# Reordering VectorE's work in a feed-forward pair, moving weight splits one batch sooner and the adapters' downward product behind a pair's first product

### What is the reference?

```python
# x, ctx: (32 batches, 128 rows, 1024), float32; 32 query heads, 8 key/value heads of 32
def xattn(query, ctx):                     # Wq, bq, Wk, bk, Wv, bv, Wo, bo
    Q, K, V = query @ Wq + bq, ctx @ Wk + bk, ctx @ Wv + bv
    ...                                    # reshape to heads; 4 query heads share one key/value head
    w = softmax(einsum('bhgqd,bhkd->bhgqk', Q, K) / sqrt(32), axis=-1)
    y = einsum('bhgqk,bhkd->bhgqd', w, V)
    ...                                    # back to (batch, row, 1024)
    return y @ Wo + bo

def ffn(x):                                # weight (1024, 1024), bias; 3 adapters of rank 16
    y = einsum('bsd,od->bso', x, weight) + bias
    A, B = lora_A[adapter_idx], lora_B[adapter_idx]      # one adapter for each batch
    lo = einsum('bsr,bor->bso', einsum('bsd,brd->bsr', x, A), B)
    return y + where(use_lora, lo, 0)

x = x + tanh(g_xattn) * xattn(layernorm(x), ctx)
x = x + tanh(g_ffn) * ffn(layernorm(x))
```

### What does the change do?

Three things are changed. In a feed-forward pair, VectorE's order differs: `outputs(i-1, 3)` stands behind the statistics of the next pair's first batch, the sum S3's low part behind that batch's normalisation, `outputs(i, 0)` behind the statistics of the second batch, and `split_u(i, 1)` behind the low parts of A11 and A12, so in front of `second_sum`. On TensorE `lora_down` follows the product A11. In the last steps of attention A12's weight is loaded one batch sooner, and A11 and A12 are split in batch 31 and at the start of the closing step; the adapter stacks' scratch tiles move to other addresses, and two memsets go to the closing step.

```diff
--- before.py
+++ after.py
@@ -159,8 +159,8 @@
             self.a_full.append(home(f"a_full{o}", [P, KC // 2, P], F32, (at + 2) * KB))
 
 
-        self.lb_raw = home("lb_raw", [P, EMBED], F32, 92 * KB)
-        self.lb_hi, self.lb_lo = (home(f"lb_{t}", [P, EMBED], F32R, at * KB) for t, at in (("hi", 96), ("lo", 92)))
+        self.lb_raw = home("lb_raw", [P, EMBED], F32, 28 * KB)
+        self.lb_hi, self.lb_lo = (home(f"lb_{t}", [P, EMBED], F32R, at * KB) for t, at in (("hi", 24), ("lo", 28)))
         self.cT, self.xT = ([home(f"{n}_{t}", [P, KC, QUAD, P], F32R, at[i] * KB) for i, t in enumerate(("hi", "lo"))]
                             for n, at in (("cT", (0, 172)), ("xT", (16, 44))))
         self.cT_raw = home("cT_raw", [P, KC, QUAD, P], F32, 172 * KB)
@@ -356,7 +356,7 @@
 
 
 
-WF_ORDER = (A11, S1, A12, S4, S3, S2, A22)
+WF_ORDER = (A11, A12, S1, S4, S3, S2, A22)
 WF_SUMS = (S3, S1, S2, A22)
 WF_BLOCK = {A11: (0, 0), A12: (1, 0), S4: (1, 1)}
 SUM_HOME = {S3: (1, 1), S1: (0, 1), S2: (0, 0), A22: (1, 0)}
@@ -658,17 +658,16 @@
                               (slice(LR, LR + ADAPTER_STACKS), args["bias"].partition_broadcast(ADAPTER_STACKS))):
                 sp.dma_start(m.lb_raw[rows, :], src).then_inc(g.lb_in_loaded, DMA)
             load_wf(A11)
+            load_wf(A12)
             sp.wait_ge(g.mask_steps, MASK_STEPS)
             load_la(Step(0))
         if a.at(BATCHES - 1):
-            load_wf(A12)
             load_x1(Step(0), 0)
             load_wf(S1)
             store_stacks()
             load_x1(Step(0), 1)
             load_wf(S4)
         if a.at(BATCHES):
-            sp.wait_ge(g.lb_stored, STACK_STORES * DMA)
             sp.wait_ge(g.lb_zeroed, 3)
             for b in range(2):
                 load_lb(Step(0), b)
@@ -915,8 +914,8 @@
         nc.tensor.matmul(ps[:, :], m.uT[b][:, :], m.lb[b][:, cols], start=(q == 3), stop=True).then_inc(g.f_done, 1)
 
     def feed_forward(i):
+        product(i, A11)
         lora_down(i)
-        product(i, A11)
         product(i, S1)
         product(i, A12)
         lora_up(i, 0)
@@ -1063,17 +1062,15 @@
                 split_wo(s - 2)
             if a.at(1) and s < 2:
                 split_wo(6 + s)
+            if a.at(BATCHES - 1) and s in (2, 3, 5, 6):
+                split_wf(*((A11, 0), (A11, 1), (A12, 0), (A12, 1))[(2, 3, 5, 6).index(s)])
             if a.at(BATCHES - 2) and s == 7:
                 act.wait_ge(g.lb_in_loaded, 2 * DMA)
                 nc.scalar.activation(m.lb_hi[:, :], m.lb_raw[:, :], ACT.Copy).then_inc(g.lb_hi, 1)
             if a.at(BATCHES):
-                if s == 1:
-                    act.wait_ge(g.lb_stored, STACK_STORES * DMA)
-                if s in (1, 2):
-                    split_wf(A11, s - 1)
-                if s in (3, 4, 5):
+                if s in (1, 3):
                     for h in range(2):
-                        split_wf((S1, A12, S4)[s - 3], h)
+                        split_wf((S1, S4)[s // 2], h)
                 if s >= 6:
                     turned_x2(Step(0), s - 6)
 
@@ -1398,17 +1395,15 @@
             if a.at(BATCHES - 1) and s == 1:
                 dve.wait_ge(g.lb_hi, 1)
                 nc.vector.tensor_tensor(m.lb_lo[:, :], m.lb_raw[:, :], m.lb_hi[:, :], ALU.subtract).then_inc(g.lb_lo, 1)
+            if a.at(BATCHES - 1) and s in (3, 5, 7):
+                split_wf(*((A11, 0), (A11, 1), (A12, 0))[s // 2 - 1])
             if a.at(BATCHES):
                 if s in (1, 4):
                     row_stats2(Step(0), s // 4)
                     before_norm(Step(0), s // 4)
                     norm(Step(0), s // 4)
-                if s in (2, 3):
-                    split_wf(A11, s - 2)
                 if s == 4:
                     split_wf(S1, 0)
-                if s == 5:
-                    split_wf(A12, 0)
                 if s == 7:
                     a_low(Step(0), A11)
                     a_low(Step(0), A12)
@@ -1506,22 +1501,22 @@
             split_wf(S4, 0)
         split_u(i, 0)
         outputs(i + (-1), 2)
-        outputs(i + (-1), 3)
         row_stats2(i + 1, 0)
         before_norm(i + 1, 0)
+        outputs(i + (-1), 3)
+        norm(i + 1, 0)
         sum_low(i, S3)
-        norm(i + 1, 0)
         if i.at(0):
             split_wf(S3, 0)
             split_wf(S2, 0)
         sum_low(i, S2)
-        outputs(i, 0)
         row_stats2(i + 1, 1)
         before_norm(i + 1, 1)
-        split_u(i, 1)
+        outputs(i, 0)
         norm(i + 1, 1)
         a_low(i + 1, A11)
         a_low(i + 1, A12)
+        split_u(i, 1)
         if i.at(0):
             split_wf(A22, 0)
         second_sum(i)
@@ -1641,11 +1636,15 @@
             if a.at(BATCHES - 2) and s == 1:
                 pool.wait_ge(g.projected, ALL_GROUPS)
                 nc.gpsimd.memset(m.lb_raw[:, :], 0.0).then_inc(g.lb_zeroed, 1)
-            if a.at(BATCHES - 1) and s in (1, 3):
-                nc.gpsimd.memset(m.lb[s // 2][:, :].bitcast(F32), 0.0).then_inc(g.lb_zeroed, 1)
             if a.at(BATCHES):
-                if s in (3, 5):
-                    split_wf((S1, A12)[s // 2 - 1])
+                if s == 0:
+                    split_wf(A12)
+                if s in (2, 3):
+                    if s == 2:
+                        pool.wait_ge(g.lb_stored, STACK_STORES * DMA)
+                    nc.gpsimd.memset(m.lb[s - 2][:, :].bitcast(F32), 0.0).then_inc(g.lb_zeroed, 1)
+                if s == 3:
+                    split_wf(S1)
                 if s in (1, 4):
                     inverse_std2(Step(0), s // 4)
                 if s == 6:
```

### What did one profiled run look like?

The page is one execution under the profiler, slowest core; times in us unless marked ns, Lnnn a source line. Parts: engine busy times, 40 slices in busy tenths (PEclk is TensorE's granted clock), DMA queues, the critical chain, the costliest instruction groups (busy, mean ns, idle before and its releaser), DMA issues.

```text
span 1647.5 us, 29806 instructions
## 1 busy us (share of the span) xinstructions
PE 1581.1 (96%) x8992; PEld 1271.4 (77%) x8992; DVE 1073.2 (65%) x1881; ACT 764.1 (46%) x2653; POOL 769.7 (47%) x602
## 2 busy tenths in 40 slices
PE   7999999999999999999999999999977999999898
PEld 6888888888888777777777777777756777777776
DVE  7444456556464466666666666666777787787776
ACT  5212212222124567777777777777762333333232
POOL 5303203113031455555555555555556667667676
PEclk9999999999999999999999999999999999999999
DMA  8876767868888655555555555555752333343432
GB/s 284 224 221 169 210 188 213 254 199 234 246 211 213 180 154 153 153 153 153 153 153 153 153 153 153 153 153 153 220 184 68 102 104 108 98 129 99 104 110 86
DMA packets 274301, 271.67 MB, mean 165 GB/s; under 512 B 84237, under 2 KB 225165, under 8 KB 274249
## 3 DMA queue, kind: packets, MB, share of 16 engines
q1 hardware_dynamic: 274248, 271.00, 59.2%
HBM read 186.21 MB, written 84.73 MB: 164 GB/s over the span
## 4 chain that ended last, share of the span: by engine, by line
PE 71%; issue 10%; DVE 9%; POOL 6%; DMA 1%; ACT 1%; DVEq 0%; SPq 0%; POOLq 0%; ACTq 0%
PE bank L760 31%; PE bank L819 21%; PE bank L784 7%; PE bank L773 6%; PE bank L800 4%; POOL a_full L1672 3%; POOL x L1686 2%; PE bank L900 2%; DVE stats L1425 1%; DVE a_op_lo L1448 1%; DVE x_out L1479 1%; DVE x_row L1440 1%; DMA bo_row<-in_bo 1%; DVE parts L1466 1%; POOL rstd L1659 1%
## 5 line engine op out<-in xcount | busy, mean ns | idle before, releaser
L1031 ACT ACTIVATE probs<-bank,neg_max 128x128 f32<-128x128 f32 x1024 | 362.8, 367 | 183.8 <-DVE neg_max L1336 183.8
L1617 POOL TENSOR_TENSOR probs<-probs,inv_sum 128x512 f32<-128x512 f32 x256 | 266.7, 1042 | 375.2 <-DVE inv_sum L1342 375.1
L1333 DVE TENSOR_REDUCE row_max<-bank 128x4 f32<-128x512 f32 x256 | 175.9, 687 | 109.3 <-PE bank L773 109.3
L1031 ACT ACTIVATION_READ_ACCUMULATOR probs<-bank,neg_max 128x1 f32 x1024 | 208.4, 204 | 0.0
L760 PE MATMUL bank<-xT_hi,wq_hi 128*128 128x512 f32 x512 | 201.2, 393 | 2.5 <-DVE v_out L1223 2.5
L760 PE MATMUL bank<-xT_lo,wq_hi 128*128 128x512 f32 x512 | 200.2, 391 | 0.0
L760 PE MATMUL bank<-xT_hi,wq_lo 128*128 128x512 f32 x512 | 199.7, 390 | 0.0
L1686 POOL TENSOR_TENSOR x<-x,parts 128x512 f32<-128x512 f32 x128 | 177.4, 1401 | 21.0 <-DVE parts L1466 14.4
L900 PE MATMUL bank<-w_op_hi,a_op_hi 128*128 128x512 f32 x448 | 180.6, 403 | 5.3 <-DVE w_op_lo L1195 3.8
L784 PEld LDWEIGHTS bank<-ident,probs 128*128 128x128 f32 x1024 | 120.8, 141 | 82.4 <-issue 33.4
L900 PE MATMUL bank<-w_op_lo,a_op_hi 128*128 128x512 f32 x448 | 175.9, 393 | 0.0
(11 more groups left out here) (120 smaller groups left out, 3524.3 us busy)
## 6 DMA issues: line engine op xcount, KB each, us to landing
q_stack<-queries SPq DMA_DIRECT2D x96, 512.0 KB, 6.7
cT_raw<-in_ctx SPq DMA_DIRECT2D x32, 512.0 KB, 6.3
x_nat<-in_x SPq DMA_DIRECT2D x32, 512.0 KB, 6.6
queries<-ring_hi SPq DMA_DIRECT2D x64, 256.0 KB, 2.8
queries<-ring_lo SPq DMA_DIRECT2D x64, 256.0 KB, 3.6
x_in<-in_x SPq DMA_DIRECT2D x32, 512.0 KB, 8.8
attended<-x_out SPq DMA_DIRECT2D x32, 512.0 KB, 8.0
x<-attended SPq DMA_DIRECT2D x32, 512.0 KB, 4.1
```

What stands on the lines that cost most here:

```text
L1031: ins = nc.scalar.activation(m.probs[s % 4][:, j, :], m.score_ps[s % 2][:, j * P:(j + 1) * P], ACT.Exp, bias=m.neg_max[:, s, j:j + 1], sca ...
L1333: nc.vector.tensor_reduce(m.row_max[:, s, :], m.score_ps[s % 2][:, :].rearrange("p (g k) -> p g k", g=GROUPS), AX_X, ALU.max).then_inc(g.r ...
L1617: nc.gpsimd.tensor_tensor(m.probs[s % 4][:, :, :], m.probs[s % 4][:, :, :], m.inv_sum[:, s, :].unsqueeze(2).broadcast_to([P, GROUPS, P]), ...
```

### How fast was the old version?

| | before |
|---|---|
| time, median of 3 runs | 1644.8 us (1643.5 to 1646.15) |
| profiled execution | 1649.26 us, span 1647.5 us |
| PE (TensorE) busy | 1581.1 us, 96% |
| DVE (VectorE) busy | 1073.2 us, 65% |
| ACT (ScalarE) busy | 764.1 us, 46% |
| POOL (GpSimd) busy | 769.7 us, 47% |
| granted TensorE clock | 0.993 |

### Faster or slower?

Run time went up by 2.0%.

| | before | after |
|---|---|---|
| time, median | 1644.8 us (1643.5 to 1646.15) | 1677.3 us (1674.1 to 1684.3) |
| ratio, 95% interval | 1 | 1.0203 (1.017 to 1.0237) |
| profiled execution, span | 1649.3 us, 1647.5 us | 1674.1 us, 1672.3 us |
| one feed-forward pair, mean of 13 | 25.71 us | 27.90 us |
| granted TensorE clock | 0.993 | 0.986 |

The account below looks back on a forecast made before the run. The loop through VectorE, GpSimd and the row load was taken to set the pair's length. 1644.8 + 24 (pairs) - 5 (step to feed-forward) = 1664, shaded to 1660 us; range 1640 to 1674, chance of slower 0.8.

Parts of the forecast that it names:

- the discount: Feed-forward pairs: of a possible 2.0 us lost a pair only 1.6 was taken, over 15 pairs: 24 us lost.
- the later rows: Next pair's second-batch rows load 1.3 us later behind the fourth output; 0.5 us back at the normalisation, net 0.8 us a pair.
- the later second sum: Adapter operand ahead of the second sum delays GpSimd's operand sums and S4's low part: up to 1.2 us more a pair.
- the shading: On the total: 1664 us lowered to 1660 for changed overlaps of GpSimd and VectorE.
- the step from attention: Step to feed-forward: three sooner VectorE splits save about 7 of TensorE's 7.72 us wait, crowding costs some 2; gain 5 us.
- The gain at the first turn: Low part no longer ahead of the normalisation: 0.6 us a pair, 9 us if later load and second sum find slack.
- The downward product behind A11: On TensorE in feed-forward: moving the downward product changes only order.

### Why the direction and the mechanism were right and the size was not

**The main cause.** In the changed order VectorE makes the next pair's first two statistics (1.28 us) ahead of the fourth output, and the output also waits 0.28 us for them to be finished. The store of that output, the adapter stack and then the next pair's second rows hang on it in one queue, so the rows are asked for 1.5 us later. VectorE's wait for them grew from 0.53 to 2.77 us in the pairs looked at (0.6 to 2.5 us in the mean), also because VectorE comes to them sooner: the first output of the pair, 0.7 us, no longer stands ahead of their statistics. With the fourth output put back ahead of the statistics (and S3's low part ahead of the normalisation) the time fell from 1677.3 to 1655.2 us, and a pair by 1.28 us. With the rows merely loaded ahead of the store and the stack, VectorE's new order kept, it fell to 1637.6 us. Putting all of VectorE's order back gave 1644.2 us, so that order made the whole loss of 33 us, and the fourth output's half of it 22 us.

The pair is a closed chain that runs from the rows' load through VectorE, GpSimd and VectorE again to the next load. The means of 13 pairs, from the starts of the instructions in the timelines, add up to its length:

| us | before | changed | changed, fourth output back |
|---|---|---|---|
| third output to the load of the rows | 3.84 | 5.35 | 3.84 |
| load to the rows' statistics | 4.26 | 4.09 | 4.26 |
| statistics to their mean and variance | 2.53 | 2.23 | 2.22 |
| normalisation to the low parts | 1.80 | 1.66 | 1.71 |
| low parts to the second sum | 1.21 | 2.52 | 2.52 |
| the rest, on VectorE and GpSimd | 12.07 | 12.05 | 12.07 |
| pair | 25.71 | 27.90 | 26.62 |

**The second cause, the rest of VectorE's order.** The forecast said that the second batch's adapter operand, put ahead of the second sum, holds up GpSimd's operand sums by 1.2 us, and that its leaving the way to the normalisation gives 0.5 us back. That is 0.7 us net. It cost 1.31 us (1.21 to 2.52 in the table), and only 0.30 us came back (2.53 to 2.23), because the output that took its place waits 0.31 us for the statistics ahead of it. GpSimd waited 2.2 us for the second sum instead of 1.0. Net it was 0.89 us: with the fourth output and S3's low part back in their old places and the rest of the new order kept, a pair took 26.62 us against 25.73 us with all of the old order restored. With the rows loaded first, the whole new order costs 25.04 - 24.33 = 0.71 us a pair.

**The step that failed: the discount.** The forecast added 0.8 us for the later rows (1.3 less the 0.5 back) and 1.2 us for the later second sum to a possible 2.0 us a pair, then took only 1.6 of it over 15 pairs and shaded the total down again from 1664 to 1660 us, as changed overlaps of GpSimd and VectorE might give something back. No row stood behind either cut. The pair grew by 2.19 us: 1.28 went with the fourth output and S3's low part put back, 0.91 stayed with the rest. Over 15 pairs the missing 0.59 us are 9 of the 17 us between 1660 and 1677.3, and the shading is 4. The other 5 are the forecast gain at the step from attention, of which the whole change shows nothing: 15 times 2.19 us is 33 us, and the time grew by 32.5. Without the two cuts the same sum gives 1644.8 + 30 - 5 = 1670 us, inside the range, which ended at 1674 us. That 2.0 lay so near 2.19 was partly luck, for the forecast's terms were off in one direction (1.5 for 1.3, 0.3 back for 0.5, 1.3 for 1.2) and two that it did not have, the quicker start of the rows' statistics and the shorter normalisation in the table, took 0.3 us back. The loop was closed: each link already had a releaser with no slack in the rows of before (0.53 us behind the load, 1.02 us behind the second sum, 0.15 us behind S4's high part), and in such a loop a delay is paid nearly in full each time round.

**The gain at the first turn** came smaller than forecast. The forecast was 0.6 us a pair, 9 us, for a low part that no longer stands ahead of the normalisation. From the third output to that normalisation it was 4.12 instead of 4.47 us in the pairs looked at, 0.35 us sooner, as the fourth output now waits 0.28 us for the statistics on that way; TensorE's wait for the normalisation fell from 14.3 to 7.5 us. It was worth nothing in time, since the pair's length was set elsewhere; the second turn waited 36.0 instead of 17.0 us.

**The step from attention was oversized.** The forecast was 7 us saved and 2 lost. With VectorE's pair order restored, what stayed of the change gained 3 us (ratio 0.9984, 0.9972 to 0.9996). The turn waited 1.65 instead of 7.72 us, but batch 31 and the closing step paid 3.4 us for the splits put into them: in that kernel TensorE waited there four times for GpSimd's probabilities (0.59, 0.82, 0.45 and 0.24 us) and once for a low part (1.31 us), where before it waited for none of these. So the cost was sized too small. In the changed kernel TensorE also waited 4.21 us in pair 0 for A22's weight, whose split VectorE now makes behind the adapter operand, where it waited 1.5 us in the kernel with the old order and before. That this wait cost time is not shown: the first of the row loads counted came at 1267.20 us in the changed kernel and at 1268.42 us with the old order. Why nothing of the 3 us shows in the changed kernel's time stays open; its four times lie 10 us apart.

**The downward product behind A11** was forecast to change nothing in time. Put back, it gave the same ratio to the kernel before, 1.0203.

**TensorE's clock** was not in the forecast. TensorE's waits at the turns grew by only 12 us (31.3 to 43.5), while its busy time for the same 8992 matmuls grew by another 12 us (1581.1 to 1592.9). Behind some of the longer waits the granted clock is down to the lower level for a few microseconds. In the first of two stretches of the changed kernel below the matmuls behind the turn take 0.63 us instead of 0.39, and from 1418 to 1420 us the clock is 0.50. Each stretch is around a second turn (1416.89 and 1360.70 us) and the product behind it; the columns are stretch, length, then busy time and instructions of TensorE's matmuls and weight loads, VectorE, ScalarE and GpSimd, then clock, DMA share and GB/s:

```profile
1416.00:1422.00 6.00, 5.11 (x19) 4.10 (x20) 4.01 (x9) 1.19 (x2) 3.78 (x3) 0.72 0.00 0
1360.00:1366.00 6.00, 5.30 (x27) 4.37 (x28) 4.35 (x10) 1.82 (x4) 3.71 (x3) 1.00 0.00 0
```

It is a companion, not the cause, in the changed kernel: its pairs with a mean clock of 1.00 took 27.7 to 28.1 us, those at 0.94 took 27.6 to 28.4 us, for VectorE, GpSimd and the row load set the length and TensorE's slowness disappears in its waits. What varies with the length is how soon the rows' statistics start after their load is issued, 3.8 us in the pairs of 27.6 us and 4.55 us in those of 28.4. Two pairs, at either clock:

```profile
1350.80:1378.90 28.10, 24.09 (x138) 18.75 (x136) 20.00 (x31) 8.35 (x14) 17.56 (x14) 1.00 0.36 99
1463.30:1490.90 27.60, 25.13 (x138) 20.15 (x136) 19.94 (x31) 8.34 (x14) 17.57 (x14) 0.94 0.36 100
```

It did eat gain in one experiment. With only the adapter operand moved behind the second sum, the time was 1668.7 us instead of an expected 1660, and there the pairs at 1.00 took 26.3 to 26.6 us and the slower-clocked ones 27.3 to 29.0 us. VectorE waits there for A22's high part behind TensorE's product: from GpSimd's addition of the second sum to the next adapter operand it was 7.6 us in the pairs at 1.00 and 8.2 to 9.6 us in the others.

### What carries over to other kernels?

Before an instruction is moved behind others, look at what its semaphore releases in the DMA queues, and at all that stands behind that in the same queue: here an output that nothing seemed to wait for released the next rows behind a store and another load. Where a row of before shows an engine already waiting for that transfer, the delay is paid nearly in full at every turn of the loop, and a forecast should not discount it unless a row shows the slack. Count also what the moved instruction must wait for in its new place: here it was 0.3 us each for two outputs put right behind the statistics. The cheap cure is often in the queue: the rows first, then the store, gave 21.7 us with the old order and 39.7 us with the new one.

### What did the runs show of the hardware?

VectorE's 128x1024 normalisation took 0.81 or about 1.7 us depending on which engine started first. It took 0.81 us when it started 0.14 or 0.12 us ahead of GpSimd's additions (with the rows loaded first), and 1.74 us when it started 0.07 us behind them (in the changed kernel). In 14 pairs each of the eight kernels of this case, the kernel before among them, there are 224 normalisations. The 28 that began 0.11 us or more ahead of GpSimd's addition took 0.81 or 0.82 us. The 196 others, from 0.09 us ahead by the profile to 0.17 us behind, took 1.65 to 1.94 us, and all of them ended 1.80 to 1.85 us after GpSimd's addition had started. The one that began 0.09 us ahead, in the kernel with the fourth output back, is the longest of them (the profile's times of GpSimd are rough):

```profile
1487.73 1.94 DVE L1435 TENSOR_SCALAR x_row<-x,mean_var,rstd 128x1024 f32<-128x1024 f32 x1 [0.66 <-POOL rstd L1658]
...
1487.82 2.97 POOL L1685 TENSOR_TENSOR x<-x,parts 128x512 f32<-128x512 f32 x2
```

Over all 32 normalisations of a kernel the mean was 1802 ns in the changed kernel and 1394 ns with the rows loaded first. That hidden 0.9 us, less some 0.4 us lost again behind it, is why the sooner load gave more than the wait that it removed: 2.86 us a pair, where the wait had shrunk by 2.3 us. The Trainium skill's page "SBUF — State Buffer", section "SBUF: two separate sides", says that GpSimd and a VectorE operation that runs in a two-port mode or reads two SBUF inputs contend for one pair of ports under an exclusive lock, which whichever starts first holds for its whole instruction. No row here names the mode of the normalisation; if it is such an operation, the order of starting decides by that rule, and the fixed end agrees with it. As an estimate from these rows, an end 1.80 to 1.85 us after GpSimd's start, less the 0.81 us that the normalisation takes by itself, lets VectorE begin its work about 1.0 us into an addition whose record is 1.28 us long. So the traces show VectorE held for most of one addition and not for its whole recorded time.

The length of TensorE's wait didn't decide alone whether its clock fell. In the changed kernel the turn at 1360.70 us came after a wait of 2.67 us and the clock stayed at 1.00 in the stretch behind it; the one at 1416.89 us came after 2.96 us and the clock was 0.72; with the adapter operand moved it fell behind a wait of 2.46 us. What else decides is left open.
